# Nine feed-forward passes regrouped into eight: the single tile of the last pass joins the pass ahead of it

### What does this kernel compute?

```python
x = x + attn(layernorm(x))            # windows of 128, stride 64, 16 heads, D = 1024
z = layernorm(x)                      # x: (4, 8192, 1024)
h = silu((z @ w1.T) * s1) * ((z @ w2.T) * s2)      # 1024 -> 4096
h = gelu((h @ h1.T) * sh1)                         # 4096 -> 4096
h = gelu((h @ h2.T) * sh2)                         # 4096 -> 4096
x = x + (h @ w3.T) * s3                            # 4096 -> 1024
```

### What was edited?

The last two groups of tiles become one of five tiles. Nothing else differs.

```diff
-FFN_PASSES = [list(range(4 * p, 4 * p + 4)) for p in range(8)] + [[32]]
+FFN_PASSES = [list(range(4 * p, 4 * p + 4)) for p in range(7)] + [[28, 29, 30, 31, 32]]
```

### What does the profiler show before the change?

One profiled execution on the slowest core, in us unless ns is written; L12 is line 12 of the kernel. 1 busy time (PEld: TensorE's weight loads), 2 busy tenths in 40 slices (PEclk: granted clock), 3 DMA queues, 4 the chain that ended last, 5 costly groups with the idle time before them and its releaser, 6 DMA issues.

```text
span 6998.6 us, 82794 instructions; the slowest of 8 cores (6976.2 to 6998.6 us)
## 1 busy us (share of the span) xinstructions
PE 6022.5 (86%) x30736; PEld 3030.6 (43%) x31241; DVE 971.4 (14%) x2429; ACT 675.9 (10%) x1178; POOL 169.1 (2%) x207
## 2 busy tenths in 40 slices
PE   4045567779999999999999999999999999999765
PEld 3033344434444444444444444444444444444455
DVE  3034445530002001100200020010002001100100
ACT  0000000011001100100110010001101100110000
POOL 1000010100000000000000000000000000000000
PEclk8577778889999999999999999999999999999877
DMA  9999950034444444444444344444444443544565
GB/s 139 118 125 127 129 83 31 28 97 156 151 152 154 151 156 148 154 151 155 150 152 156 145 159 154 151 152 155 151 155 154 149 152 139 164 151 154 184 220 203
DMA packets 199804, 1006.39 MB, mean 144 GB/s; under 512 B 22320, under 2 KB 22384, under 8 KB 113152
## 3 DMA queue, kind: packets, MB, share of 16 engines
q1 hardware_dynamic: 176256, 830.55, 34.3%
q0 software_dynamic: 23168, 170.52, 15.5%
HBM read 1067.56 MB, written 126.35 MB: 171 GB/s over the span
## 4 chain that ended last, share of the span: by engine, by line
PE 80%; DMA 6%; another core or an unknown queue 5%; DVE 4%; issue 3%; POOL 1%; ACT 1%; DVEq 0%; POOLq 0%; SPq 0%; ACTq 0%
PE Z L843 52%; PE Z L882 6%; PE Z L797 6%; PE Z L783 6%; PE Z L602 3%; PE Z L633 2%; DMA p_wbig<-h2s 2%; PE Z L659 2%; DMA p_wbig<-h1s 1%; PE Z L531 1%; POOL a_xm L546 1%; PE Z L403 1%; DMA p_w12r<-w1s 1%; DMA p_wbig<-w3s 1%
## 5 line engine op out<-in xcount | busy, mean ns | idle before, releaser
L843 PE MATMUL Z<-f_bT,p_wbig 128*128 128x512 bf16 (+1 forms) x9048 | 1855.0, 367 | 69.5 <-DMA p_wbig<-h2s 59.7
L843 PE MATMUL Z<-f_aT,p_wbig 128*128 128x512 bf16 (+1 forms) x9056 | 1850.8, 366 | 67.6 <-DMA p_wbig<-h1s 57.9
L843 PEld LDWEIGHTS Z<-f_bT,p_wbig 128*128 128x128 bf16 x9216 | 888.0, 101 | 1035.1 <-issue 69.5
L843 PEld LDWEIGHTS Z<-f_aT,p_wbig 128*128 128x128 bf16 x9216 | 884.0, 100 | 1033.6 <-issue 67.7
L897 DVE TENSOR_SCALAR f_o3T<-Z,p_s 128x512 f32<-128x512 f32 (+1 forms) x72 | 50.9, 706 | 4273.1 <-PE Z L882 4273.1
L797 PE MATMUL Z<-f_lnfm,p_w12r 128*128 128x512 bf16 (+1 forms) x2272 | 513.2, 369 | 40.5 <-DMA p_w12r<-w2s 25.7
L783 PE MATMUL Z<-f_lnfm,p_w12r 128*128 128x512 bf16 (+1 forms) x2248 | 511.2, 369 | 24.9 <-DMA p_w12r<-w1s 20.7
L882 PE MATMUL Z<-f_aT,p_wbig 128*128 128x512 bf16 (+1 forms) x2264 | 465.9, 365 | 19.3 <-DMA p_wbig<-w3s 16.4
L403 PE MATMUL Z<-p_idf,a_lntm 128*128 128x128 f32 x264 | 82.9, 420 | 461.4 <-DVE a_lnfm L407 213.0
L863 ACT ACTIVATE f_aT<-Z,p_sh 128x512 bf16<-128x512 f32 (+1 forms) x288 | 187.7, 652 | 1735.5 <-PE Z L843 1735.5
L797 PEld LDWEIGHTS Z<-f_lnfm,p_w12r 128*128 128x128 bf16 x2304 | 222.6, 101 | 293.1 <-issue 60.1
(11 more groups left out here) (83 smaller groups left out, 2000.4 us busy)
## 6 DMA issues: line engine op xcount, KB each, us to landing
p_wbig<-h1s SPq DMA_DIRECT2D x288, 1024.0 KB, 5.2
p_wbig<-h2s SPq DMA_DIRECT2D x288, 1024.0 KB, 5.1
p_w12r<-w1s SPq DMA_DIRECT2D x288, 256.0 KB, 2.8
p_w12r<-w2s SPq DMA_DIRECT2D x288, 256.0 KB, 2.7
p_wbig<-w3s SPq DMA_DIRECT2D x72, 1024.0 KB, 4.9
h1s<-h1b POOLq DMA_DIRECT2D x8, 4096.0 KB, 305.7
h2s<-h2b POOLq DMA_DIRECT2D x8, 4096.0 KB, 127.4
a_x<-x_ext POOLq DMA_DIRECT2D x33, 512.0 KB, 62.8
```

The costliest lines, as they stand in the source:

```text
L843: N0=N0: e.matmul(zb[:, 0:N0], wbig[ws][:, ic * 128:ic * 128 + 128], src[:, ic * TPMAX:ic * TPMAX + N0], start=(ic == 0), stop=(ic == NHC ...
```

### How fast was the old version?

| | before |
|---|---|
| median of 3 runs | 7226.43 us |
| profiled execution: its time | 7000.19 us |
| profiled execution: span of the slowest core | 6998.6 us |
| PE busy (matmul) | 6022.5 us, 86% of the span, x30736 |
| PEld busy (weight load) | 3030.6 us, 43%, x31241 |
| DVE, ACT, POOL busy | 971.4, 675.9, 169.1 us |
| HBM read, written | 1067.56 MB, 126.35 MB |
| chain that ended last | PE 80%, DMA 6%, DVE 4%, issue 3% |

### What was predicted before the run?

It took the eighth pass as bound by TensorE and the ninth as mostly waiting for weights; 420 - 158 - 5, about 255 us less, gives 7226 - 255 = 6971 us, range 6900 to 7060 us.

### Faster or slower?

Run time went down by 3.8%.

The kernel got faster. Over ten runs of each kernel the median went from 7306.57 us to 6749.27 us; the ratio is 0.9623, 95% interval [0.9596, 0.9651], which is the change of 7226.43 us to about 6954 us. In some executions the cores of one die run at a lower granted clock, and they lift the medians of before; the ratio leaves such runs out, and so does the pair of profiled executions, 7000.19 us before and 6748.26 us after, 251.9 us apart.

A forecast was written before the change was run, and what follows sets the result against it.

The forecast's parts named there:

- The pass removed: Ninth feed-forward pass, one tile: dropping it, first weight load to end of last product, saves 420 us.
- The work added: Eighth pass: 2816 more matmuls of 128 columns at 56 ns each add 158 us.
- The end: End of the kernel: output transposes and stores of four more tiles add some 5 us.
- The strongest way to slower: Joined pass: granted clock only 0.75, short matmuls 97 ns, pass near 1170 us, time near 7370 us; chance given: little.
- the base: Whole kernel before: the 7226 us from which the forecast saving of about 255 us was taken.

### Why was the prediction right?

The kernel before did its feed-forward part in nine passes, each of which reads all weights, and the last held one tile of 128 rows. The change puts that tile into the eighth pass. The main cause of the gain (252 us between the profiled executions, a ratio of 0.9623) is that it drops one such reading, 92 MB, and with it a pass whose length the delivery of its weights had set: with its loads alone left out, and all its matmuls kept, that pass took 188 us instead of 420. TensorE's work for the tile moved into the pass ahead, where it takes 155 us.

**The pass removed: 420 us, right.** It ran from 6563 to 6983 us, with nothing beside it. With it went 8 us of hand-over ahead of it, from the start of the eighth pass's last eviction at 6554.6 us to the ninth's first weight load at 6562.9 us, which the sum had left out.

**The work added: 158 us forecast, 155 us measured.** From its first weight load to the start of its last eviction the eighth pass took 610.4 us before (the first two rows, from the timeline of before) and 765.6 us after (the other two).

```profile
5944.15 1.50 PEld L783 LDWEIGHTS Z<-f_lnfm,p_w12r 128*128 128x128 bf16 x8
6554.59 0.75 DVE L897 TENSOR_SCALAR f_o3T<-Z,p_s 128x512 f32<-128x512 f32 x1 [6.16 <-PE Z L882]
...
5955.20 0.10 PEld L783 LDWEIGHTS Z<-f_lnfm,p_w12r 128*128 128x128 bf16 x1
6720.77 0.89 DVE L897 TENSOR_SCALAR f_o3T<-Z,p_s 128x640 f32<-128x640 f32 x1 [7.81 <-PE Z L890]
```

The forecast was 2816 matmuls of 128 columns at 56 ns, a rate read where the short pass had its weights and ran at the full clock. It held between long matmuls: a pair of one long and one short matmul, each with its own weight load, takes 272 ns, 216 + 56, so both weight loads are hidden. The Trainium skill (TensorE: Matmul & The Clock Gate, "Back-to-back issue gap") states 81 ns for a stream of weight loads and matmuls of 128 columns, and 131 ns for 512; this case's traces show 56 and 216, and the measurement decides. An estimate by the page's 81 ns would have put the addition at 228 us.

**The end: 5 us forecast, 10 measured.** Five tiles are transposed back and stored behind the last product: from the start of the last eviction to the end of the span it took 15.5 us before and 25.9 after. The buffers for the result are two, and from the third tile on each addition waits for an earlier store. Normalizing the fifth tile at the start of the pass took 3.5 us more, which was not in the sum.

Together 420 + 8 - 155 - 10 - 4 = 259 us; the profiled executions differ by 251.9 us, and 5 us of the rest is that the feed-forward part began later after the change (1491.6 against 1486.2 us), in a part that is not touched. That the forecast's 255 comes so near is in part luck: the two terms left out (+8, -4) and the two mis-sized ones (+3, -5) all but cancel, and the cores of one execution alone differ by 22 us before and 14 after.

**The clock: feared, and no term.** The strongest way to slower was that the mixed stream would be granted only the 0.75 of the ninth pass. It was granted 1.00. Its price was wrong besides: (606 + 273) / 0.75 divides both the 606 us of the eighth pass and the 273 us of the added matmuls by 0.75, though the 273 (97 ns each) were already taken at the lower clock; 606 / 0.75 + 273 gives 1081 us and a time near 7280 us, which is within 2% of 7226. In the ninth pass the lower clock followed from the waits: without its loads the same matmuls were granted 0.98. It cost little there: with the last two passes cut to three and two tiles, the ninth was granted 0.98, did twice the columns, and still took 424 us at 219 GB/s. No run kept one tile and its loads at the full clock, so that it cost nothing is not shown. But the gain must not be told as a gain in clock. The Trainium skill describes the same pattern for thin products (TensorE: Matmul & The Clock Gate, "HAM oscillation — how this bites in real kernels"): where the matmuls on one block are shorter than the wait for the next, the engine falls back to 1.2 GHz at each block. The ninth pass's mean of 0.76 agrees in part: the weight loads of some blocks come at 97 ns each, of others at 56, so it did not fall at every block. What no row bears out here is that curing it would have paid.

**What the prediction left unsaid: why the pass was slow at its weights.** It was not the memory's limit. Two buffers are a ring in which a load starts only when the matmuls on that buffer are done; 6.0 us to landing and 2 to 3 us of use leave on average 1.3 loads in flight (223 GB/s x 6.0 us / 1.049 MB). With four large buffers in place of two the same pass read 304 GB/s and took 309 us, and the kernel 0.984 of its time. A deeper ring in that pass alone brought less than half of what joining brought.

**What was off: the base.** The 255 us were taken off a median of 7226 us, which gave 6971; that median stood 226 us over the profiled 7000.19 us, and the difference has nothing to do with the change. Off 7000 the same sum gives 6745, and 6748.26 was measured. So the measured time itself lies below the whole stated range of 6900 to 7060 us. The forecast holds for the change: as a ratio, 0.965 was forecast and 0.9623 measured, which is 6954 us on the median that it started from.

### What carries over to other kernels?

Where every pass reads all weights, a pass has a least price that its rows don't change: here 420 us, for one tile and for two, and 309 us for one tile with a deeper ring of buffers. A remainder belongs in the pass ahead if the buffers hold it; its own columns then cost their bare rate, if that pass is bound by TensorE. Before crediting a low granted clock with lost time, look for a run in which the clock is full and the waits are not gone.

### What was not expected of the hardware?

- Both weight loads of a pair of matmuls, one of 512 columns and one of 128, add nothing that shows: 272 ns a pair, with four records in it, where such matmuls in streams of their own take 216 and 56 ns.
- A load of 1 MB took 4.8 us to land at 157 GB/s (a pass of four tiles), 6.0 us at 223 GB/s (one tile, two buffers) and 10 us at about 335 GB/s (one tile, four buffers): the landing time and the rate rise together.
- Twice the columns in a pass that waits for weights raised its mean granted clock from 0.76 to 0.98 and left its time nearly as it was, 424 us against 420.
